# Attention with a gated expert layer on eight cores: small jobs in another order, tokens normalised on GpSimd by halves, tail by query tiles

### What does this kernel compute?

```python
x = hidden_states                                   # 1 x 2048 x 128
xn = layernorm(x)
# attention, 16 heads of 64
q, k, v = heads(xn @ Wq), heads(xn @ Wk), heads(xn @ Wv)
scores = q @ k.T + rel_bias_emb[bucket(key - query)]   # buckets saturate at distance 91
s = (softmax(scores) @ v) @ Wo
# 8 experts of 512, the best 2 of each token
logits = xn @ Wr + br
gates = softmax(top_k(logits, 2)), zero elsewhere
f = sum_e gates[:, e] * (relu(xn @ W1[e] + b1[e]) @ W2[e] + b2[e])
out = x + s * silu(f)
```

### Which lines change?

The orders of the small jobs change in the setup and in the eight steps. The normalisation of the tokens moves from VectorE to GpSimd; deviations and their inverses are computed for each half of the tokens. The last pair's context, projection, sum and store are done by query tile; GpSimd finishes the first tile and VectorE the second, and two queues store them.

```diff
 TENSOR_ORDER = jobs(
-    "xq.0 u.0 a.0 a.1 up.0 u.1 route.0 up.1 q.0 a.2 x.0 a.3 x.1 down.0 q.1 x.2 b.0 k.0 up.2 k.1 x.3 b.1 m.0 k.2 m.1 up.3 "
-    "k.3 down.1 m.2 b.2 m.3 m.4 down.2 b.3 m.5 m.6 gt.0 up.4 bias2.0 m.7 m.8 down.3 m.9 up.5 q.2 m.10 m.11 down.4 m.12 "
-    "up.6 m.13 q.3 m.14 down.5 m.15 k.4 up.7 down.6 k.5 down.7")
+    "u.0 u.1 xq.0 a.0 a.1 up.0 q.0 route.0 up.1 a.2 x.0 x.1 a.3 down.0 q.1 x.2 b.0 k.0 up.2 k.1 x.3 b.1 m.0 k.2 m.1 "
+    "up.3 k.3 down.1 m.2 m.3 b.2 b.3 m.4 m.5 down.2 gt.0 up.4 m.6 up.5 bias2.0 m.7 m.8 m.9 down.3 m.10 q.2 m.11 "
+    "down.4 m.12 up.6 q.3 m.13 m.14 down.5 k.4 m.15 up.7 k.5 down.6 down.7")
...
 POOL_ORDER = jobs(
-    "k.0 w_low.0 k.1 w_low.1 v.0 w_low.2 w_low.3 w_low.4 w_low.5 w_low.6 marks.0 xh_low.0 w_low.7 xh_low.1 xh_low.2 "
-    "xh_low.3")
+    "w_low.0 k.0 norm.0 norm.1 k.1 w_low.1 norm.2 norm.3 v.0 w_low.2 w_low.3 w_low.4 xh_low.0 w_low.5 xh_low.1 "
+    "marks.0 w_low.6 xh_low.2 w_low.7 xh_low.3")
...
 TENSOR_STEPS = [[jobs(slot) for slot in step.split("|")] for step in (
-    "max.0||max.1", "keys_first.1|keys_second.1|", "max.2||max.3", "max.4||", "out_first.0|out_second.0|max.5", "max.6||max.7",
-    "||", "keys_first.0|keys_second.0|")]
+    "max.0||max.1", "|keys_first.1|keys_second.1", "||max.2 max.3", "||", "max.4 out_first.0 out_second.0|max.5|", "max.6||max.7", "|keys_first.0|", "|keys_second.0|")]
 SCALAR_STEPS = [jobs(step) for step in (
-    "exp.0 high.0", "exp.0 high.0", "exp.0 k_high.1 ctx.0 high.0", "exp.0 high.0", "exp.0 high.0", "exp.0 high.0", "exp.0 high.0",
-    "exp.0 high.0")]
+    "exp.0 high.0", "exp.0 high.0", "k_high.1 exp.0 ctx.0 high.0", "exp.0 high.0", "exp.0 high.0", "exp.0 high.0", "exp.0 high.0", "exp.0 high.0")]
 FIRST_OF_STEP = [jobs(step) for step in ("k_high.0", "", "", "", "", "", "", "")]
 VECTOR_STEPS = [jobs(step) for step in (
-    "near.0 k_low.0 max.0 max.1", "near.0", "near.0 k_low.1 max.2 ctx.0", "max.3 max.4", "heads.0 heads.1 max.5", "max.6 max.7", "combine.0", "")]
+    "near.0", "k_low.0 max.0 near.0 max.1", "near.0 k_low.1 ctx.0 max.2", "max.3", "max.4 heads.0 heads.1 max.5", "max.6 max.7", "combine.0", "")]
...
+                def normalise(c):
+
+                    pool.wait_ge(scale_ready, c // 2 + 1)
+                    nc.gpsimd.memset(xe[:, c * TC:(c + 1) * TC, 0:1], 1.0).then_inc(xe_ready, 1)
+                    for t in range(c * TC, (c + 1) * TC):
+                        nc.gpsimd.tensor_scalar(xe[:, t, 1:], xe[:, t, 1:], mv[:, t, 0:1], rs[:, t:t + 1], ALU.subtract,
+                                                ALU.mult).then_inc(xe_ready, 1)
...
+                pool.wait_ge(acc_ready, 1)
+                nc.gpsimd.tensor_tensor(acc[:, 0, :], acc[:, 0, :], y[:, 0, :], ALU.mult).then_inc(pchain, 1)
+                pool.wait_ge(pchain, 4)
+                nc.gpsimd.tensor_tensor(y[:, 0, :], acc[:, 0, :], x_own[:, 0, :], ALU.add).then_inc(res_ready[0], 1)
...
-                save_lower_ctx(NPAIR - 1)
+                act.wait_ge(pv_done[0], NPAIR * STEPS)
+                wait_both(act, o_ready, NPAIR - 1)
+                for t in range(QT):
+                    nc.scalar.activation(tile_of(ctx_s[:, :], t), tile_of(CT[:, 0:CH], t), ACT.Copy).then_inc(ctx_lower, 1)
+                act.wait_ge(res_ready[1], 1)
+                act.dma_start(out[P:2 * P, :], y[:, 1, :]).then_inc(out_done, 16)
...
-                save_ctx(NPAIR - 1)
-
+                for t in range(QT):
+                    dve.wait_ge(ctx_lower, NPAIR + t)
+                    if t == 0:
+                        dve.wait_ge(pv_done[1], NPAIR * STEPS)
+                    nc.vector.tensor_tensor(tile_of(ctx_s[:, :], t), tile_of(CT[:, CH:2 * CH], t), tile_of(ctx_s[:, :], t), ALU.add).then_inc(ctx_saved, 1)
```

More of the change, by code:

```diff
@@ L33 @@
 KEY_ORDER = [0, 1, STEPS - 1, *range(2, STEPS - 1)]
-NEAR_STEPS = 3
+NEAR_STEPS = [KEY_ORDER.index(block) for block in (0, 1, STEPS - 1)]
+OWN, NEXT, PREV = NEAR_STEPS
 CH = 512
@@ L82 @@
 TENSOR_ORDER = jobs(
[3 rows of a table removed]
[3 rows of a table added]
 SCALAR_ORDER = jobs(
-    "own.0 xq.0 w.0 u.0 a.0 a.1 w.1 hidden.0 u.1 stats.1 exp.0 hidden.1 q.0 padded.0 a.2 x.0 w.2 a.3 w.3 x.1 q.1 x.2 b.0 k.0 k.1 x.3 "
-    "hidden.2 b.1 k.2 hidden.3 k.3 w.4 w.5 b.2 b.3 gt.0 hidden.4 w.6 xh.0 hidden.5 q.2 xh.1 w.7 xh.2 hidden.6 q.3 "
-    "k.4 hidden.7 k.5 xh.3")
[3 rows of a table added]
 VECTOR_ORDER = jobs(
[4 rows of a table removed]
[4 rows of a table added]
 POOL_ORDER = jobs(
-    "k.0 w_low.0 k.1 w_low.1 v.0 w_low.2 w_low.3 w_low.4 w_low.5 w_low.6 marks.0 xh_low.0 w_low.7 xh_low.1 xh_low.2 "
-    "xh_low.3")
+    "w_low.0 k.0 norm.0 norm.1 k.1 w_low.1 norm.2 norm.3 v.0 w_low.2 w_low.3 w_low.4 xh_low.0 w_low.5 xh_low.1 "
+    "marks.0 w_low.6 xh_low.2 w_low.7 xh_low.3")
 LOAD_ORDER = jobs(
-    "x_own.0 q.0 diffs.0 k.0 w1.0 x.0 router.0 router_bias.0 x.1 w1.1 b1.0 w2.0 w1.2 w2.1 store.0 v.0 o.0 w1.3 far.0 "
-    "tables.0 w1.4 tables.1 b2.0 w2.2 w2.3 w1.5 w1.6 tables.2 w2.4 w1.7 w2.5 w2.6 row.0 w2.7")
+    "x_own.0 diffs.0 q.0 w1.0 x.0 w1.1 k.0 x.1 b1.0 w1.2 b2.0 v.0 w2.0 far.0 w1.3 router.0 router_bias.0 w2.1 o.0 "
+    "w1.4 store.0 w1.5 w1.6 w2.2 tables.0 w2.3 tables.1 w2.4 w1.7 tables.2 w2.5 w2.6 w2.7 row.0")
 TENSOR_STEPS = [[jobs(slot) for slot in step.split("|")] for step in (
-    "max.0||max.1", "keys_first.1|keys_second.1|", "max.2||max.3", "max.4||", "out_first.0|out_second.0|max.5", "max.6||max.7",
-    "||", "keys_first.0|keys_second.0|")]
+    "max.0||max.1", "|keys_first.1|keys_second.1", "||max.2 max.3", "||", "max.4 out_first.0 out_second.0|max.5|", "max.6||max.7", "|keys_first.0|", "|keys_second.0|")]
 SCALAR_STEPS = [jobs(step) for step in (
-    "exp.0 high.0", "exp.0 high.0", "exp.0 k_high.1 ctx.0 high.0", "exp.0 high.0", "exp.0 high.0", "exp.0 high.0", "exp.0 high.0",
-    "exp.0 high.0")]
+    "exp.0 high.0", "exp.0 high.0", "k_high.1 exp.0 ctx.0 high.0", "exp.0 high.0", "exp.0 high.0", "exp.0 high.0", "exp.0 high.0", "exp.0 high.0")]
 FIRST_OF_STEP = [jobs(step) for step in ("k_high.0", "", "", "", "", "", "", "")]
 VECTOR_STEPS = [jobs(step) for step in (
-    "near.0 k_low.0 max.0 max.1", "near.0", "near.0 k_low.1 max.2 ctx.0", "max.3 max.4", "heads.0 heads.1 max.5", "max.6 max.7", "combine.0", "")]
+    "near.0", "k_low.0 max.0 near.0 max.1", "near.0 k_low.1 ctx.0 max.2", "max.3", "max.4 heads.0 heads.1 max.5", "max.6 max.7", "combine.0", "")]
 SHARES = [job for job in TENSOR_ORDER if job[0] in ("down", "bias2")]
@@ L234, in build @@
             [s_(f"{n}{r}") for r in range(2)] for n in ("sm_ready", "st_ready", "pv_done", "keys_half", "keys_ready", "o_half", "o_ready"))
-        ctx_lower, ctx_saved, o_read, res_ready = (s_(n) for n in ("ctx_lower", "ctx_saved", "o_read", "res_ready"))
+        ctx_lower, ctx_saved, o_read, acc_ready = (s_(n) for n in ("ctx_lower", "ctx_saved", "o_read", "acc_ready"))
+        res_ready = [s_(f"res_ready{t}") for t in range(QT)]
         place_of = lambda *job: DB[TWO_BANK_JOBS.index(job) % 2]
         out_place = lambda g: place_of("out_first", 0, g + 1) if g + 1 < NPAIR else DB[len(TWO_BANK_JOBS) % 2]
+        tile_of = lambda ap, t: ap.rearrange("p (h q) -> p h q", h=2)[:, :, t * P:(t + 1) * P]
         def wait_both(engine, pair, count):
@@ L323, in _ @@
                     if g + TR < NPAIR:
-                        sp.wait_ge(near_done, (g + 1) * NEAR_STEPS)
+                        sp.wait_ge(near_done, (g + 1) * len(NEAR_STEPS))
                         load_tables(g + TR)
                     load_row(g + 1)
-                sp.wait_ge(res_ready, 1)
-                sp.dma_start(out.rearrange("(t p) d -> p t d", p=P), y[:, :, :]).then_inc(out_done, 16)
-                sp.wait_ge(out_done, 16)
+                sp.wait_ge(res_ready[0], 1)
+                sp.dma_start(out[0:P, :], y[:, 0, :]).then_inc(out_done, 16)
+                sp.wait_ge(out_done, 32)
             @block.gpsimd
@@ L379, in lift @@
                     nc.gpsimd.tensor_scalar(far_h[:, :, :], raw(far_h[:, :, :]), marks[:, 0:1], None, ALU.mult).then_inc(far_chain, 1)
-                setup = {"marks": lambda i: lift(), "k": free_keys, "v": lambda i: free_values(), "w_low": low_w, "xh_low": low_tokens}
+                setup = {"norm": normalise, "marks": lambda i: lift(), "k": free_keys, "v": lambda i: free_values(), "w_low": low_w, "xh_low": low_tokens}
                 for kind, i in POOL_ORDER:
@@ L474, in tokens @@
                 def tokens(c):
-                    pe.wait_ge(xe_ready, c + 1)
+                    pe.wait_ge(xe_ready, (c + 1) * (TC + 1))
                     bank = small_bank(("x", c))
@@ L674, in _ @@
                             values(n - LAG, i)
-                pe.wait_ge(ctx_saved, NPAIR)
                 if len(TWO_BANK_JOBS) >= 2:
@@ L681, in _ @@
                         q0 = h * NQ + t * P
+                        if h == 0:
+                            pe.wait_ge(ctx_saved, NPAIR + t)
```

(51 more changed lines are left out.)

### What does the profiler show before the change?

How to read it: one execution, slowest core, us unless ns; L and a number is a source line. 1 busy time by engine, 2 the same in 40 slices (tenths; PEclk the granted TensorE clock), 3 DMA queues, 4 the chain that set the end, 5 groups by cost and what they waited for, 6 DMA issues and landing times.

```text
span 334.5 us, 6229 instructions; the slowest of 8 cores (326.8 to 334.5 us)
## 1 busy us (share of the span) xinstructions
PE 274.0 (82%) x2414; PEld 218.1 (65%) x2414; DVE 198.0 (59%) x382; ACT 185.6 (55%) x228; POOL 175.1 (52%) x150
## 2 busy tenths in 40 slices
PE   0886987997759887987998699879887986988992
PEld 0565866996448666865886478558666765765871
DVE  2389465583664356844667474767447764743783
ACT  1384433651456655665564667466656646666850
POOL 1415002541357756665677478467656765784450
PEclk9999697998769997999799999999999999999999
DMA  6959802101020002001100200020000000000000
GB/s 151 271 142 197 229 13 82 33 2 32 1 71 0 2 12 60 0 2 43 28 3 0 72 0 2 0 72 2 0 2 0 2 3 1 3 0 2 2 0 16
DMA packets 17533, 13.00 MB, mean 39 GB/s; under 512 B 10024, under 2 KB 14896, under 8 KB 17504
## 3 DMA queue, kind: packets, MB, share of 16 engines
q1 hardware_dynamic: 17312, 12.54, 15.5%
q10 hardware_dynamic: 192, 0.07, 0.1%
HBM read 12.38 MB, written 0.20 MB: 38 GB/s over the span
## 4 chain that ended last, share of the span: by engine, by line
PE 45%; DVE 26%; issue 12%; ACT 7%; DMA 6%; SPq 2%; POOL 0%; DVEq 0%; ACTq 0%
PE CT L586 11%; PE ST L561 9%; PE DB L510 4%; DVE mx L1013 4%; ACT PR L790 3%; PE ST L566 3%; DVE ST L1043 3%; PE DB L615 3%; DMA MR<-nm 3%; DVE DB L983 3%; DVE K L1058 3%; DMA W<-in_w 3%; DVE acc L1080 2%; PE DB L632 2%; SPq L300 2%
## 5 line engine op out<-in xcount | busy, mean ns | idle before, releaser
L390 POOL TENSOR_TENSOR PL<-PR,PH 128x512 fp32r<-128x512 f32 x120 | 152.5, 1293 | 92.3 <-ACT PH L797 81.9
L790 ACT ACTIVATE PR<-ST 128x1024 f32<-128x1024 f32 x64 | 65.7, 1026 | 89.9 <-DVE ST L1043 49.5
L797 ACT ACTIVATE PH<-PR 128x1024 fp32r<-128x1024 f32 x64 | 67.9, 1061 | 6.6 <-ACT PR L790 0.8
L1013 DVE TENSOR_REDUCE mx<-DB 128x4 f32<-128x1024 f32 x56 | 66.8, 1221 | 5.7 <-PE DB L615 4.8
L586 PE MATMUL CT<-PH,xh 64*128 64x512 f32 x256 | 53.9, 416 | 0.9 <-DVE PL L1100 0.5
L586 PE MATMUL CT<-PL,xh 64*128 64x512 f32 x256 | 51.7, 399 | 0.0
L586 PE MATMUL CT<-PH,xl 64*128 64x512 f32 x256 | 51.6, 398 | 0.0
L561 PE MATMUL ST<-Qh,K 64*128 64x256 f32 x384 | 41.7, 295 | 5.2 <-ACT PR L790 5.2
L561 PEld LDWEIGHTS ST<-Qh,K 64*128 64x128 f32 x384 | 33.5, 196 | 13.7 <-ACT PR L790 11.3
L615 PE MATMUL DB<-K,Qh 64*128 64x512 f32 x80 | 18.7, 468 | 23.4 <-DVE K L1058 12.4
L1043 DVE TENSOR_TENSOR ST<-ST,tab 128x512 f32<-128x512 f32 (+1 forms) x16 | 9.7, 655 | 35.5 <-PE ST L566 35.5
(11 more groups left out here) (151 smaller groups left out, 440.4 us busy)
## 6 DMA issues: line engine op xcount, KB each, us to landing
W<-in_w SPq DMA_DIRECT2D x16, 256.0 KB, 5.0
tab<-bias_by_distance SPq DMA_DIRECT2D x8, 384.0 KB, 3.2
edge<-bias_by_distance SPq DMA_DIRECT2D x16, 90.0 KB, 3.4
xe<-in_x SPq DMA_DIRECT2D x2, 512.0 KB, 9.5
PR<-in_wqT SPq DMA_DIRECT2D x1, 512.0 KB, 7.3
PR<-in_wkT SPq DMA_DIRECT2D x1, 512.0 KB, 8.3
PR<-in_wvT SPq DMA_DIRECT2D x1, 512.0 KB, 5.5
PR<-in_wo SPq DMA_DIRECT2D x1, 512.0 KB, 6.4
```

What stands on the lines that cost most here:

```text
L390: nc.gpsimd.tensor_tensor(PL[:, n % RS, :, h, :], PR[:, n % RP, :, h, :], raw(PH[:, n % RS, :, h, :]), ALU.subtract).then_inc(lo_done, 1)
L790: nc.scalar.activation(PR[:, n % RP, :, :, :].rearrange("p i h q -> p h i q"), ST[:, :].rearrange("p (h i q) -> p h i q", i=2, h=2), ACT.E ...
L797: nc.scalar.activation(PH[:, n % RS, :, :, :], PR[:, n % RP, :, :, :], ACT.Copy).then_inc(hi_done, 1)
L1013: nc.vector.reduce_max(mx[:, :, t, 2 * c:2 * c + 2], place_of("max", j, g)[:, :].rearrange("p (h s k) -> p h s k", h=2, s=2), AX).then_inc ...
```

### How long did it take before?

| | before |
|---|---|
| median of the runs | 336.27 us |
| profiled execution, its own time | 336.27 us |
| span of the slowest core | 334.5 us |
| spans of the cores | 326.8 to 334.5 us |
| TensorE busy | 274.0 us (82%) |
| VectorE busy | 198.0 us (59%) |
| ScalarE busy | 185.6 us (55%) |
| GpSimd busy | 175.1 us (52%) |
| chain that ended last | PE 45%, DVE 26%, issue 12%, ACT 7%, DMA 6% |

### What happened to the run time?

The kernel now needs 10.2% less time.

| | before | after |
|---|---|---|
| median of the runs | 336.71 us (10 runs) | 302.49 us (11 runs, 300.46 to 305.34) |
| ratio, 95% interval | | 0.898 (0.8945 to 0.9014) |
| profiled execution, its own time | 336.27 us | 302.11 us |
| span of the slowest core | 334.5 us | 300.3 us |

The account below looks back on a forecast made before the run. TensorE's waits between small jobs were taken to bound the attention pairs; 336.3 - 20 (pairs) - 3 (setup) - 1 (tail) = 312 us, put at 314 for reappearing gaps, 8 times in 10 between 304 and 325.

Parts of the forecast that it names:

- What bounds the kernel: Eight attention pairs: TensorE bounds them, each about 31 us with matmuls filling some 25, the rest waits from small jobs' order.
- The pairs' size: Seven pairs that prepare a later one: 2.9 us saved per pair, 20 us in all; the last pair keeps its length.
- The key copy ahead of the exponential, with the maxima behind the values: Step 2 of each pair: of a 2.21 us wait for the fourth maximum's bank, 0.2 to 0.4 stays, 1.9 saved.
- The near bias ahead of the second maximum, with keys a slot later: Step 1 of each pair: near bias before the second maximum, keys one slot later behind the first; about 0.9 us saved.
- The context saved sooner: In each of the seven pairs: saving the context sooner gains 0.7 us.
- The outputs back to back: In each of the seven pairs: two output halves back to back behind a maximum cost 0.6 us.
- Step 0: First step of each pair: keeps its wait of about 1 us, as the same near bias and exponential stand there.
- The 2 us that were put on top of the sum: Whole kernel: 312 raised to 314 us, as some gaps reappear as waits for exponentials or the row of maxima.
- The setup: Before the pairs: normalisation on GpSimd by halves starts before the second half's statistics, 3 us saved.
- way to slower: GpSimd's slow normalisation holds back weight splits by 10 us, pairs save only 5: 341 us; slower by over 2%: chance 0.03.
- The tail: After the pairs: copy, addition and projection overlap by query tiles instead of forming a chain, 1 us saved.

### Why was the prediction right in its direction and wrong in its size?

The time, 302.5 us, lies under the range that began at 304. Two terms of the sum were mis-sized, in opposite directions: the gain in the pairs, 20 us forecast and 32.5 measured, and the gain in the setup, 3 us forecast and 0.1 measured. The second miss hides part of the first, by luck.

**What bounds the kernel: right.** It said that TensorE's waits between small jobs bound the pairs. The seven pairs fell from 216.4 to 183.9 us, with the busy time of VectorE, ScalarE and GpSimd unchanged within 1 us and TensorE's idle time down from 32.5 to 11.1 us on the slowest cores. With the new lists of the eight steps alone, in the old kernel, the pairs took 184.9 us and the kernel 306.98 instead of 335.24. The prediction had no term for TensorE's clock, which rose with it: the granted clock over the pairs went from 0.96 to 0.99. **The order of the small jobs within the pairs' steps is the main cause: 32.5 us of a gain of 34.2.**

**The pairs' size: the step that failed.** The prediction took 2.9 us from each pair, 20 in all; a pair lost 4.65 on average. By terms:

- The key copy ahead of the exponential, with the maxima behind the values: 1.9 forecast, 2.34 measured in step 2. Of the wait 0.2 to 0.4 us should have stayed, and 0.22 did on average: it is gone in six pairs and 1.4 to 1.9 us in the first. What was too small is the wait that the prediction started from, 2.21 us in one pair, where step 2 held 2.47 us of idle time on average. With the copy's swap alone the kernel took 322.1 us, 12.3 us less in the pairs.
- The near bias ahead of the second maximum, with keys a slot later: 0.9 forecast, 1.04 measured in step 1. By itself it gained almost nothing: with the near bias moved alone step 1 lost 0.46 us and the kernel took 334.7 us against 335.2. The wait for the copy stayed as it was, 2.46 us, and step 3 grew by 0.23 us, because 44 of 56 steps 3 ran partly or wholly at the lower clock instead of 24; at the upper level the step took 3.28 us in both kernels. Copy and near bias alone give 12.3 and 0.7 us; with both of them and the keys and maxima a slot later the pairs took 192.45 us, 24 us less.
- The context saved sooner: 0.7 forecast, 1.33 measured in step 3, of which 0.23 is a maximum moved to step 4. The mean of step 3 over the cores and pairs was 3.68 us before, because 24 of 56 touched the lower clock. At the upper level it was 3.28 us, and 2.33 after the change: 0.95 less, and without the moved maximum 0.72, level with the forecast. So the term holds for the waits, and what it missed, 0.4 us a pair, is the clock. No run moved the context alone, so the 0.72 is its share by the place and not by a test.
- The outputs back to back: a loss of 0.6 forecast. Steps 4 and 5 together grew by 0.26 us, and 0.23 of that is the maximum moved there. Back to back the outputs wait 0.2 us for each other, but VectorE has read them before step 5's first maximum needs their bank. With the outputs put apart again steps 4 and 5 took 6.82 us instead of 6.80. The prediction counted the new wait and not the old one that went. So a cost stood in the sum where there was none.
- Step 0 was forecast unchanged and lost 0.15; steps 6 and 7 lost 0.05 together.

The four differences sum to 0.44 + 0.14 + 0.63 + 0.34 (0.6 forecast, 0.26 measured) = 1.55 us, with step 0 and the end 1.75 a pair, over seven pairs 12.2 us. That takes the sum of 312 to 300; the setup that gave nothing brings it back to 303. The 2 us that were put on top of the sum, for gaps that would reappear, did not come: on the slowest cores the waits for exponentials fell from 5.2 to 3.5 us and those for the row of maxima went from 2.2 to 2.5.

**The setup: the step that failed in the other direction.** 3 us were forecast, for a normalisation that starts earlier, and 0.1 measured (first exponential at 81.9 and 81.8 us, where kernels with the same setup differ by up to 4.5). It did start earlier, at 19.4 us instead of 21.5 on the slowest cores. But a chunk of tokens takes GpSimd 3.23 us, and the second expert's weight split, also GpSimd's, came at 26.89 us; TensorE waited 5.61 us for it. TensorE's first transpose of tokens stands behind that expert in its new list and came at 30.4 us on average over the cores, where it had come at 22.1; with the normalisation back on VectorE it came at 26.7. With the normalisation back on VectorE and all else as changed, the split came at 16.39, the setup ended at 77.2 us and the kernel took 298.7 us, with 3.4 us less in the mean span of the cores. So the new orders of the setup were worth some 3 to 5 us, and GpSimd's normalisation gave them back. The prediction named this as its way to slower, with a delay of 10 us; the split is late by 9 us on average over the cores, and about half of that reaches the end of the setup. The new orders have a wait of their own as well: TensorE stands 1.5 to 5.2 us for the router's weights, whose load comes later, and no core had that wait before. No run moved that load back.

The Trainium skill, GPSIMD Engine Reference, section Engine selection, sends an elementwise operation on a tile to VectorE; the traces agree, with 0.826 us for one tile of 128x127 on GpSimd against 0.34 on VectorE. The same row has one-input instructions at "roughly line-rate" on GpSimd; this one reads one tile and took 2.4 times as long as on VectorE, and the measurement decides. By the same page of the Trainium skill, section Specifications, GpSimd shares its SBUF interfaces with VectorE and contends with VectorE instructions that have two SBUF inputs or run in a 2-port mode; one such tile took VectorE 1.94 us beside a GpSimd instruction of 1.89 us, and the trace does not show in which mode it ran.

**The tail: right.** 1 us was forecast; 1.05 measured after the last exponential (13.5 to 12.45 us). The last pair itself grew by 0.4 us, which was not forecast: it has no maxima, so the outputs' wait and place in step 4 are not given back there. With the outputs apart it took 18.7 us again.

### What carries over to other kernels?

Measure a static schedule by the length of its steps, over all rounds and cores, before and after: a sum from waits read in one round missed more than a third of what was to be had. Read the granted clock of each step beside its length. A shorter step can be paid for by a lower clock in another one (3.2 us off step 1 in seven pairs brought the kernel 0.5 us), and a long wait that goes can bring clock on top. So try a group of moves together, and for each wait that a move adds look for the one that it takes away a step later. Before moving work to an idle engine, look at what already queues behind it there: here 13 us of normalisation among the weight splits made the setup 3 to 5 us longer.

### What did the runs show of the hardware that was not expected?

GpSimd took 0.825 to 0.834 us for every one of the 16 tiles of the normalisation (128x127, fp32, two scalars per partition), while VectorE took 0.33 to 0.34 where nothing ran beside it. VectorE's same instruction stretched to 1.94 us while GpSimd subtracted values beside it for 1.89 us, so the advantage holds only where the two are kept apart in time.

The same step of the pairs took 3.28 us at a granted clock of 1.00 and 4.69 at 0.50. How often it met the lower level depended on the order of jobs elsewhere: 24 of 56 steps before, 7 with the key copy ahead of the exponential, which cut the wait in step 2, and 44 with the near bias alone moved, which cut step 1 and left that wait.
